# A transformer block on one core: small loads alone on one queue, three PSUM banks for the first products, mask rows copied at once, feed-forward weights loaded inside the loop

## The chip, the cores and the metric

The kernel runs on 1 core of one Trainium2 chip. Its engines work in parallel, each through its own list of instructions in program order, and they meet through semaphores: PE (TensorE, matrix products), DVE (VectorE), ACT (ScalarE), POOL (GpSimd), and SP (SyncE), which here only issues transfers (DMA). ACT can issue transfers too; SP and ACT each have a queue of their own. PSUM is the memory into which PE writes, 8 banks of 128 x 512 f32. The metric is the device time of one execution in microseconds (us), and the number that counts is the median over several runs.

## What is computed

The input x is 8 batches of 256 tokens with 128 channels. Everything is f32 unless it is said otherwise.

```python
styles = cond @ (affine_w / 8).T + affine_b                 # 8 x 128
dcoefs = rsqrt(sum((weight * styles)**2) + 1e-8)
y = clip(((x * styles) @ weight.T) * dcoefs + bias, -256, 256)
q, k = rope(y @ Wq.T + bq), rope(y @ Wk.T + bk)             # 16 heads of 8
v = y @ Wv.T + bv
x = x + softmax(causal(q @ k.T / sqrt(8))) @ v @ Wo.T + bo
U = (cond @ W_dec + b_dec).reshape(8, 129, 30)              # a weight and a bias per batch
o = x @ (U @ V)[:, :-1] + (U @ V)[:, -1:]
x = x + gelu(o @ bin(w1).T + b1) @ bin(w2).T + b2           # bin(w) = mean|w| of a row * sign(w)
```

## The kernel before

It keeps channels on the partitions and handles one batch at a time. `B` = 8 batches, `L` = 256, `SLOTS` = 3.

**Front of a batch b.** `modulate(b)` (ACT) scales x by the style into `XM`. `y_product(b)` (PE) multiplies with the weight, `demodulate(b)` (ACT) scales into `Y1`, `clip(b)` (DVE) writes `Y`. `qk_product(b)` (PE) forms q and k, `take_qk(b)` (ACT) adds the biases into `QK`, `v_product(b)` and `take_v(b)` do the same for v into `VA`. All of these products go through one PSUM bank, `PIN`. Rope follows: a cosine product (`RC`), two sine products (`RS`) and their sum (`RP`), on DVE for batch 0, on POOL from batch 2 on, and shared for batch 1. `part1(b)` (ACT) rounds the sum to bf16, and `split` (DVE for batch 0, POOL after that) makes two further bf16 parts of the rest.

**Moving it into place.** On SP `store_parts(b)` writes the parts to DRAM (4 transfers of 128 KB), and `stack_rows(b)` reads them back, transposed, into the operands `QS[b % 3]` and `KS[b % 3]` (8 transfers of 64 or 128 KB, four for each half of the heads). Rows 48 to 127 of these operands hold constants for the causal mask; `set_rows(0)` and `set_rows(1)` (DVE) write them for slots 0 and 1, and `copy_rows` (issued by ACT) copies those of slot 0 into slot 2 by two transfers of 78 and 80 rows of 8 KB.

**Attention of a batch.** `scores_for_max(b, n)`, n = 0 to 11 (PE), computes scores with queries on the partitions into three banks `PSM`, and `reduce_max(b, n)` (DVE) takes their maxima. `split_max` (DVE), `turn_max` (PE, through a corner of `PIN`) and `take_max` (ACT) turn the maxima of half the heads into rows, and `place_max` (SP, 2 transfers of 4 KB) puts them into `QS`. Then `scores(b, u)`, u = 0 to 11 (PE), into three banks `PST`, `exponent(b, u)` (ACT) and `pv` (PE) into `POUT`. `take_out`, `turn_out`, `normalise`, `turn_heads`, `take_heads`, `out_product` and `residual` finish the batch into `X1`.

**The loop.** Every engine runs the loop `for s in range(B - 1)` with 12 ticks, written by hand in the same pattern: in tick t of round s PE does `scores_for_max(s + 1, t)` and `scores(s, t)`, with the end of batch s - 1 and the front of batch s + 3 put between them. After the loop come the last batch's scores, the products with the decoded weights, and the feed-forward part (`o2_product`, `h_product`, `f_product` on PE, `hidden` on ACT, `finish` on DVE).

**Side work.** `decode(n)` (PE) forms the decoder output of `cond` in four pieces, `take_decoded` (ACT) stores it, and `turn_decoded` (SP, in round 4) turns it through DRAM. `signs` and `mean_magnitudes` (ACT) prepare the feed-forward weights from `W12` and `W12N`.

**Loads.** SP issues seven small loads, in this order: `CONDAFF` (72 KB), `WVEC` (69.5 KB), x of batch 0 (128 KB), `WQKV` (192 KB), `ROWSB` (160 KB), `ROPE` (256 KB), x of batch 1 (128 KB). At the same time ACT issues six in `load_bulk`: `WDEC` (967.5 KB), x of batches 2 to 7 (768 KB), `MATS` (128 KB), `VDEC` (136 KB), `W12` and `W12N` (512 KB each). In the profile's names `W<-w` is the load of `W12`, and the tiles inside `PX` (`WDEC`, `W12N`, `ABS`) are shown as `PX`.

## Time and profile before

| | |
|---|---|
| median of 3 runs | 188.08 us (186.8 to 188.41) |
| the profiled execution, its own time | 186.44 us |
| its span in the trace | 184.6 us |
| mean granted TensorE clock | 0.952 of full |
| PE, DVE, ACT, POOL busy | 147.9, 102.5, 102.5, 59.1 us |

The span is what the trace covers; 1.84 us lie around it. Busy time is the time in which an engine executed, without the issuing of transfers and without waits. In the views below an engine's row gives, in brackets, the idle time just before and the event that ended it. `PIN`, `PSM`, `PST`, `POUT` are PSUM banks.

### The profile page before, as it was taken

The page shows a single profiled execution, that of the slowest core. Times are in us where ns is not written, and L with a number is a line of the kernel's source. Part 1 is how long each engine was busy: PE and PEld are TensorE (multiplying, and loading weights), DVE is VectorE, ACT ScalarE, POOL GpSimd, SP SyncE. Part 2 cuts the span into 40 slices and gives each one's busy share as a digit, 9 for nine tenths or more (in the row PEclk, how much of TensorE's full clock was granted, in tenths as well). Part 3 has the DMA queues.
Part 4 walks back from the last instruction along what each step waited for, and adds up shares of the span by engine and source line. Part 5 has one row for each costly group of instructions (what it writes and reads, how often), then busy time and mean ns, then how long its engine had stood idle before and what let it go on. Part 6 is the DMA issues. An engine that isn't in the chain of part 4 may idle for free.

```text
span 184.6 us, 4123 instructions
## 1 busy us (share of the span) xinstructions
PE 147.9 (80%) x1574; PEld 105.6 (57%) x1574; DVE 102.5 (56%) x200; ACT 102.5 (56%) x213; POOL 59.1 (32%) x60
## 2 busy tenths in 40 slices
PE   0224890099578999999999999579999999999992
PEld 0202340076466686886886987476889765454461
DVE  0105794086869488587685985764982502050253
ACT  3103354005799599596895976552875767444230
POOL 7000043206849638568388296050000000000000
PEclk9999998557999999999999999978999999999999
DMA  5980078557127354446382283452000000001013
GB/s 190 384 320 0 0 206 212 164 154 113 51 75 174 90 133 75 118 104 108 91 166 68 80 157 90 83 135 47 5 2 5 2 4 0 0 0 57 0 57 114
DMA packets 14801, 17.69 MB, mean 96 GB/s; under 512 B 2166, under 2 KB 12006, under 8 KB 14612
## 3 DMA queue, kind: packets, MB, share of 16 engines
q1 hardware_dynamic: 13830, 13.05, 28.8%
q10 hardware_dynamic: 952, 4.39, 7.4%
q8 instruction: 12, 0.20, 0.5%
q14 instruction: 7, 0.06, 0.1%
HBM read 10.64 MB, written 5.37 MB: 87 GB/s over the span
## 4 chain that ended last, share of the span: by engine, by line
PE 34%; POOL 28%; issue 18%; DMA 8%; ACT 4%; DVE 4%; SPq 3%; POOLq 0%; ACTq 0%
POOL RS L870 8%; PE PST L555 6%; PE PSM L573 6%; DMA X<-xT 5%; POOL REST L884 4%; POOL PARTS L890 4%; POOL RP L878 4%; POOL RC L863 4%; PE POUT L432 3%; ACT PARTS L689 3%; POOL PARTS L887 2%; PE PIN L543 2%; PE PSM L565 2%; PE PSM L555 2%; PE PST L409 2%
## 5 line engine op out<-in xcount | busy, mean ns | idle before, releaser
L972 DVE TENSOR_REDUCE MX<-PSM 128x2 f32<-128x512 f32 (+1 forms) x96 | 61.5, 683 | 30.0 <-PE PSM L379 29.4
L704 ACT ACTIVATE PX<-PST 128x512 f32<-128x512 f32 x96 | 52.2, 591 | 11.5 <-PE PST L410 8.8
L379 PE MATMUL PSM<-KS,QS 128*128 128x128 bf16 x256 | 35.4, 230 | 9.3 <-DMA KS<-parts 9.1
L379 PEld LDWEIGHTS PSM<-KS,QS 128*128 128x128 bf16 x256 | 22.2, 103 | 12.4 <-DMA KS<-parts 9.5
L863 POOL TENSOR_TENSOR RC<-QK,ROPE 128x512 f32<-128x512 f32 x7 | 9.9, 1417 | 47.6 <-ACT QK L682 47.6
L409 PE MATMUL PST<-QS,KS 128*128 128x128 bf16 x128 | 21.3, 221 | 3.7 <-DMA QS<-NM 2.9
L377 PE MATMUL PSM<-KS,QS 65*128 65x128 bf16 x128 | 22.6, 230 | 0.2 <-DVE MX L972 0.2
L432 PE MATMUL POUT<-PX,VA 128*32 128x256 f32 x256 | 20.4, 391 | 1.9 <-ACT PX L704 1.9
L410 PE MATMUL PST<-QS,KS 65*128 65x128 bf16 x128 | 21.3, 221 | 0.0
L682 ACT ACTIVATE QK<-PIN,WVEC 128x256 f32<-128x256 f32 x16 | 6.7, 470 | 16.6 <-PE PIN L353 16.3
L409 PEld LDWEIGHTS PST<-QS,KS 128*128 128x128 bf16 x128 | 12.3, 99 | 5.8 <-DMA QS<-NM 3.7
L870 POOL TENSOR_TENSOR RS<-QK,ROPE 64x512 f32<-64x512 f32 x12 | 15.3, 1279 | 0.9
L377 PEld LDWEIGHTS PSM<-KS,QS 65*128 65x128 bf16 x128 | 12.9, 103 | 2.5 <-DVE MX L972 1.6
L410 PEld LDWEIGHTS PST<-QS,KS 65*128 65x128 bf16 x128 | 12.6, 98 | 1.2
L415 PE MATMUL PST<-QS,KS 128*128 128x128 bf16 x128 | 12.7, 224 | 0.5 <-ACT PX L704 0.5
L435 PE MATMUL POUT<-PX,VA 128*32 128x128 f32 x256 | 12.8, 273 | 0.0
L730 ACT ACTIVATE NM<-PIN 16x256 bf16<-16x256 bf16 x16 | 5.8, 363 | 12.1 <-PE PIN L392 12.1
L435 PEld LDWEIGHTS POUT<-PX,VA 128*32 128x32 f32 x256 | 8.4, 111 | 5.8 <-issue 0.4
L555 PE MATMUL PST<-PX,SG1F 128*128 128x512 f32 x24 | 11.6, 597 | 0.0
L352 PE MATMUL PIN<-Y,WQKV 128*128 128x256 f32 x16 | 6.8, 512 | 5.8 <-DVE Y L941 5.8
L813 ACT ACTIVATE PX<-PST,WVEC,ALPHA 128x512 f32<-128x512 f32 x12 | 9.0, 777 | 4.0 <-PE PST L555 3.8
L573 PE MATMUL PSM<-PX,SG2F 128*128 128x512 f32 x24 | 11.1, 592 | 0.0
(95 smaller groups left out, 233.3 us busy)
## 6 DMA issues: line engine op xcount, KB each, us to landing
parts<-PARTS SPq DMA_DIRECT2D x32, 128.0 KB, 1.9
KS<-parts SPq DMA_DIRECT2D x16, 128.0 KB, 3.9
QS<-parts SPq DMA_DIRECT2D x16, 128.0 KB, 3.9
QS<-parts SPq DMA_DIRECT2D x16, 64.0 KB, 3.6
KS<-parts SPq DMA_DIRECT2D x16, 64.0 KB, 4.1
PX<-wdec ACTq DMA_DIRECT2D x1, 967.5 KB, 4.9
X<-xT ACTq DMA_DIRECT2D x1, 768.0 KB, 7.0
outT<-PX SPq DMA_DIRECT2D x3, 256.0 KB, 2.5
```

Of the source, the lines that this page charges most:

```text
L377: mm(out[:, at:at + P], QS[s][0:KST, h, q], KS[s][0:KST, h, 0:P], start=True, stop=True)
L379: m = mm(out[:, at:at + P], QS[s][:, h, q], KS[s][:, h, q], start=True, stop=True)
L409: mm(out[:, i * L:i * L + P], KS[s][:, h, 0:P], QS[s][:, h, 0:P], start=True, stop=True)
L410: m = mm(out[:, i * L + P:(i + 1) * L], KS[s][0:KST, h, 0:P], QS[s][0:KST, h, P:L], start=True, stop=True)
L432: mm(POUT[32 * j:32 * j + 32, cols:cols + L], values(b, 0, half, g, j), PX[:, px + g, j * L:(j + 1) * L], start=(g == 0), stop=False, skip ...
L435: m = mm(POUT[32 * j:32 * j + 32, cols + P:cols + L], values(b, 1, half, g, j), PX[:, px + 2, (4 * g + j) * P:(4 * g + j + 1) * P], start= ...
L555: mm(PH[n][:, :], SG1F[:, n * P:(n + 1) * P], O2[:, p % 2, :], start=True, stop=True) \
L573: m = mm(PF[p % 2][:, :], SG2F[:, n * P:(n + 1) * P], HS[p % 2][:, n, :], start=(n == 0), stop=(n == NF - 1))
L704: nc.scalar.activation(PX[:, 6 * (b % 2) + u // 2, 512 * (u % 2):512 * (u % 2) + 512], PST[(12 * b + u) % 3][:, :], ACT.Exp, scale=float(D ...
L863: pool.tensor_tensor(RC[:, :, :], QK[:, :, :], ROPE[:, 0, :].unsqueeze(1).to_broadcast([P, 2, L]), ALU.mult).then_inc(rope_cos, 1)
L870: pool.tensor_tensor(RS[o:o + 64, :, :], QK[a:a + 64, :, :], ROPE[a:a + 64, 1, :].unsqueeze(1).to_broadcast([64, 2, L]), ALU.mult) \
L972: v.tensor_reduce(MX[:, b % 2, t, h0:h0 + nh], PSM[(12 * b + n) % 3][:, :].rearrange("p (h k) -> p h k", h=nh), AX.X, ALU.max) \
```

## The change

- **Loads.** `WDEC` and x of batches 2 to 7 go to SP's queue, behind the seven small loads. ACT issues nothing at the start. `MATS`, `VDEC`, `W12`, `W12N` are issued by ACT in tick 0 of round 1 (`load_ffn`). `W12N` gets a tile of its own, and `ABS` lies in `FT`.
- **Banks.** `PFRONT` gives the products of batch 0 the bank `PIN`, those of batch 1 `PSM[1]` and those of batch 2 `PSM[2]`. `y_product(1)` and `y_product(2)` no longer wait for the batch ahead of them to leave `PIN`. `scores_for_max(0, 1)` and `(0, 2)` wait for `take_v(1)` and `take_v(2)` instead.
- **Order of the front.** On PE `y_product(1)` stands ahead of `v_product(0)`, and `qk_product(2)`, `v_product(2)` ahead of all scores. On ACT `demodulate(0)` stands ahead of `modulate(1)`, `copy_rows` right behind `take_qk(0)`, and `mean_magnitudes` moves to round 6. On DVE `clip(1)` moves ahead of the rope sum, `clip(2)` ahead of that of batch 1, and `set_rows(1)` behind it; `split_max(0, 0)` follows the ninth maximum instead of the sixth.
- **First maxima.** The first `place_max(0, 0)` is issued by ACT (`place_first_max`), right behind `take_max(0, 0)`.
- **Loop and end.** `signs` moves from round 0 to round 5, `modulate(s + 4)` from tick 8 to tick 11. On PE the second `pv`, `turn_out` and `turn_max` stand behind the tick's `scores_for_max`, and `out_product` moves from tick 6 to tick 9; `normalise` moves by one tick. The order after the loop is changed in a dozen places.

```diff
+        W12N = sb("W12N", [P, 2, F])
...
-        W12N = PX[:, 10, :].rearrange("p (s f) -> p s f", s=2)
-        ABS = PX[:, 11, 0:F]
...
+        ABS = FT[:, 1, :]
...
+        PFRONT = [PIN, PSM[1], PSM[2]] + [PIN] * (B - SLOTS)
...
             sp.dma_start(X[:, L:2 * L], xT[:, L:2 * L]).then_inc(in_x1, 16)
+            sp.dma_start(WDEC[:, :], wdec).then_inc(in_dec, 16)
+            sp.dma_start(X[:, 2 * L:], xT[:, 2 * L:]).then_inc(in_x, 16)
...
-                if 0 <= s + 1 < B:
+                if 0 < s + 1 < B:
                     place_max(s + 1, 0)
...
                 if b == 0:
                     pe.wait_ge(prep, 1)
-                else:
-                    pe.wait_ge(v_ready, b)
                 if b >= SLOTS:
+                    pe.wait_ge(v_ready, b if b > SLOTS else 1)
                     pe.wait_ge(m_sb, 2 * (b - SLOTS) + 2)
-                mm(PIN[:, 0:L], WM[:, :], XM[:, b % 2, :], start=True, stop=True).then_inc(y_psum, 1)
+                mm(PFRONT[b][:, 0:L], WM[:, :], XM[:, b % 2, :], start=True, stop=True).then_inc(y_psum, 1)
...
+                if b == 0 and n in (1, 2):
+                    pe.wait_ge(v_ready, n + 1)
...
-                    if tick == 9:
-                        turn_max(s + 1, 0)
+                    if tick == 9 and tail:
+                        out_product(s - 1)
                     scores_for_max(s + 1, tick)
...
+                    if tick == 3 and tail:
+                        turn_out(s - 1)
...
-                    if tick == 6 and tail:
-                        out_product(s - 1)
+                    if tick == 9:
+                        turn_max(s + 1, 0)
...
+            def place_first_max(half):
+
+                act.wait_ge(m_sb, half + 1)
+                for part in range(2):
+                    act.dma_start(QS[0][MROW + part:MROW + part + 1, 8 * half:8 * half + 8, :],
+                                  NM[8 * part:8 * part + 8, half, :]).then_inc(m_rows[0][half], 16)
...
+                    if tick == 0 and s == 1:
+                        load_ffn()
+                    if tick == 0 and s == 6:
+                        mean_magnitudes()
...
+                    if tick == 5 and s == 5:
+                        signs()
...
-                    if tick == 8 and s + 4 < B:
-                        modulate(s + 4)
...
+                    if tick == 11 and s + 4 < B:
+                        modulate(s + 4)
```

ACT at the start, before (line numbers of the kernel before; `XM` is `modulate`, `DEM` the square root of the demodulation, `Y` is `demodulate`, `QK` is `take_qk`, `VA` is `take_v`, `PARTS` is `part1`):

```order
L645 DMA PX<-wdec 128x1935
L646 DMA X<-xT 128x1536
...
L666 ACTIVATE XM<-X,STY 128x256 [waits prep,in_x0]
L754 ACTIVATE DEM<-DEM 128x8 [waits prep]
L666 ACTIVATE XM<-X,STY 128x256 [waits in_x1]
L674 ACTIVATE Y<-PIN,WVEC,DCO 128x256 [waits y_psum,prep]
L682 ACTIVATE QK<-PIN,WVEC 128x256 [waits qk_psum]
L682 ACTIVATE QK<-PIN,WVEC 128x256
L696 ACTIVATE VA<-PIN 128x32x8 [waits v_psum,va_set]
L674 ACTIVATE Y<-PIN,WVEC,DCO 128x256 [waits y_ready,y_psum]
L689 ACTIVATE PARTS<-RP 128x512 [waits rope_ready]
```

The same place of the changed kernel, with its own line numbers:

```order
L668 ACTIVATE XM<-X,STY 128x256 [waits prep,in_x0]
L763 ACTIVATE DEM<-DEM 128x8 [waits prep]
L676 ACTIVATE Y<-PIN,WVEC,DCO 128x256 [waits y_psum,prep]
L668 ACTIVATE XM<-X,STY 128x256 [waits in_x1]
L684 ACTIVATE QK<-PIN,WVEC 128x256 [waits qk_psum]
L684 ACTIVATE QK<-PIN,WVEC 128x256
L650 DMA QS<-QS 78x4096 [waits rows_set]
L651 DMA KS<-KS 80x4096
L676 ACTIVATE Y<-PSM,WVEC,DCO 128x256 [waits y_ready,y_psum]
L668 ACTIVATE XM<-X,STY 128x256 [waits y_psum,in_x]
L691 ACTIVATE PARTS<-RP 128x512 [waits rope_ready]
```

The wait for x of batch 1 (`in_x1`) now stands behind `demodulate(0)`, and two transfer issues, `demodulate(1)` and `modulate(2)` stand ahead of the first `part1`.

PE around the first scores, before (`L352`, `L353` are `qk_product(2)`, `L359` is `v_product(2)`, `L377`, `L379` are `scores_for_max(0, n)`):

```order
L344 MATMUL PIN<-XM,WVEC 128x256
L379 MATMUL PSM0<-KS0,QS0 128x128 x4
L379 MATMUL PSM1<-KS0,QS0 128x128 x4
...
L352 MATMUL PIN<-Y,WQKV 128x256
L353 MATMUL PIN<-Y,WQKV 128x256
L379 MATMUL PSM0<-KS0,QS0 128x128 x4
L379 MATMUL PSM1<-KS0,QS0 128x128 x4
L359 MATMUL PIN<-WQKV,Y 128x128 x2
```

PE of the changed kernel from the second `y_product` to the last product ahead of the scores:

```order
L346 MATMUL PSM1<-XM,WVEC 128x256
L471 MATMUL PST0<-PX,CONDAFF 16x512
L354 MATMUL PSM1<-Y,WQKV 128x256
L355 MATMUL PSM1<-Y,WQKV 128x256
L346 MATMUL PSM2<-XM,WVEC 128x256
L471 MATMUL PST1<-PX,CONDAFF 16x512
L361 MATMUL PIN<-WQKV,Y 128x128 x2
L471 MATMUL PST2<-PX,CONDAFF 16x512
L354 MATMUL PSM2<-Y,WQKV 128x256
L355 MATMUL PSM2<-Y,WQKV 128x256
```

All f32 products of batch 2 now stand ahead of the first scores, in a bank of their own.

## Rows read from the trace of the kernel before

**Rows 1.** The page's part 1: busy time of each engine, share, instructions.

```profile
PE 147.9 (80%) x1574; PEld 105.6 (57%) x1574; DVE 102.5 (56%) x200; ACT 102.5 (56%) x213; POOL 59.1 (32%) x60
```

**Rows 2.** Stretches (start:end, length), busy us by engine, granted clock, DMA share, GB/s.

```profile
48.65:60.10 11.45, 9.60 (x134) 7.74 (x136) 9.02 (x17) 10.87 (x23) 8.04 (x7) 1.00 0.49 120
60.10:72.80 12.70, 12.36 (x190) 10.14 (x186) 9.13 (x18) 9.88 (x23) 8.04 (x7) 1.00 0.48 108
...
117.90:121.16 3.26, 0.36 (x3) 0.01 (x1) 1.06 (x4) 0.10 (x1) 0.60 (x1) 1.00 0.17 46
...
139.80:181.24 41.44, 41.26 (x227) 24.41 (x226) 12.77 (x26) 21.30 (x34) 0.00 (x0) 1.00 0.05 20
```

**Rows 3.** The same view, stretches of the front, read for their transfers.

```profile
2.00:6.00 4.00, 0.00 (x0) 0.00 (x0) 0.00 (x0) 0.22 (x2) 1.84 (x7) 1.00 0.98 348
...
26.00:30.00 4.00, 1.76 (x6) 0.41 (x4) 3.73 (x4) 2.40 (x12) 1.84 (x1) 1.00 0.95 231
30.00:36.00 6.00, 0.00 (x0) 0.00 (x0) 0.00 (x0) 0.94 (x2) 2.92 (x3) 0.54 0.62 171
```

**Rows 4.** Timeline of the first 22 us: start, duration, engine, instruction [idle before].

```profile
1.16 0.42 SPq L243 DMA_DIRECT2D WVEC<-wvecs  x1
...
6.98 0.59 PE L332 MATMUL PIN<-CONDAFF 64*128 64x8 f32 x2 [6.98 <-DMA WVEC<-wvecs]
...
9.07 1.22 PE L344 MATMUL PIN<-XM,WVEC 128*128 128x256 f32 x2
...
13.96 0.51 ACT L666 ACTIVATE XM<-X,STY 128x256 f32<-128x256 f32 x1 [4.55 <-DMA X<-xT]
14.37 0.55 ACT L674 ACTIVATE Y<-PIN,WVEC,DCO 128x256 f32<-128x256 f32 x1
...
17.47 0.84 ACT L682 ACTIVATE QK<-PIN,WVEC 128x256 f32<-128x256 f32 x2 [2.55 <-PE PIN L353]
```

**Rows 5.** Timeline from 21.9 us to the first exponent.

```profile
21.91 0.62 ACT L689 ACTIVATE PARTS<-RP 128x512 bf16<-128x512 f32 x1
...
24.66 0.94 ACTq L654 DMA_DIRECT2D QS<-QS  x1
...
25.54 2.29 POOL L863 TENSOR_TENSOR RC<-QK,ROPE 128x512 f32<-128x512 f32 x1 [21.64 <-ACT QK L682]
...
26.27 0.34 SPq L280 DMA_DIRECT2D QS<-parts  x1
...
26.65 3.57 SPq L281 DMA_DIRECT2D KS<-parts  x1
...
36.90 1.03 PE L379 MATMUL PSM<-KS,QS 128*128 128x128 bf16 x8 [9.14 <-DMA KS<-parts]
...
39.66 0.42 SPq L281 DMA_DIRECT2D KS<-parts  x1
...
42.57 1.29 DVE L972 TENSOR_REDUCE MX<-PSM 128x4 f32<-128x512 f32 x2 [0.73 <-PE PSM L379]
...
44.54 2.48 DVE L972 TENSOR_REDUCE MX<-PSM 128x2 f32<-128x512 f32 x4 [0.69 <-PE PSM L379]
```

**Rows 6.** The transfers' list: issues by line, KB each, median us to landing.

```profile
KS<-parts SPq DMA_DIRECT2D x16, 64.0 KB, 4.1
...
CONDAFF<-condaff SPq DMA_DIRECT2D x1, 72.0 KB, 2.3
```

**Rows 7.** Timeline, ACT alone: the magnitudes' first and last, first exponent, signs, round 1.

```profile
26.55 0.30 ACT L742 ACTIVATE PX<-PX 128x128 f32<-128x128 f32 x1
...
28.38 0.19 ACT L745 ACTIVATION_READ_ACCUMULATOR PX<-PX 128x1 f32 x1
...
50.59 0.60 ACT L704 ACTIVATE PX<-PST 128x512 f32<-128x512 f32 x1
...
56.06 0.62 ACT L735 ACTIVATE SG1F<-W 128x512 f32<-128x512 f32 x1
...
62.66 0.37 ACT L730 ACTIVATE NM<-PIN 16x256 bf16<-16x256 bf16 x1 [1.69 <-PE PIN L392]
```

More of the change, by code:

```diff
@@ L485, in _ @@
             qk_product(1)
+            y_product(2)
             decode(1)
+            v_product(0)
+            decode(2)
+            qk_product(2)
             v_product(1)
-            decode(2)
-            y_product(2)
+            v_product(2)
             scores_for_max(0, 0)
@@ L510, in _ @@
                         pv(s - 1, 0, 0)
-                        pv(s - 1, 0, 1)
-                    if tick == 3 and tail:
-                        turn_out(s - 1)
                     if tick == 4 and front:
@@ L582, in _ @@
             pv(B - 2, 1, 1)
-            turn_max(B - 1, 1)
             scores(B - 1, 0)
@@ L586, in _ @@
             decode_weights()
+            turn_max(B - 1, 1)
             scores(B - 1, 2)
@@ L636, in _ @@
             f_product(2, 1)
+            h_product(3, 3)
             f_product(2, 2)
@@ L757, in _ @@
             load_root()
-            load_bulk()
             modulate(0)
             demodulation_root()
+            demodulate(0)
             modulate(1)
-            demodulate(0)
             take_qk(0)
-            take_v(0)
+            copy_rows()
             demodulate(1)
+            modulate(2)
             part1(0)
             take_qk(1)
-            modulate(2)
-            copy_rows()
-            take_v(1)
-            mean_magnitudes()
-            part1(1)
-            demodulate(2)
-            take_qk(2)
-            modulate(3)
+            demodulate(2)
+            modulate(3)
+            part1(1)
+            take_v(0)
+            take_qk(2)
+            take_v(1)
             take_v(2)
-            take_max(0, 0)
             take_decoded(0)
@@ L780, in _ @@
             take_decoded(2)
+            take_max(0, 0)
+            place_first_max(0)
             take_decoded(3)
@@ L797, in _ @@
                         take_v(s + 3)
-                    if tick == 7 and s == 0:
-                        signs()
-                    if tick == 8 and s + 4 < B:
-                        modulate(s + 4)
                     if tick == 9:
                         take_max(s + 1, 0)
+                    if tick == 11 and s + 4 < B:
+                        modulate(s + 4)
                     if tick == 11 and front:
@@ L817, in _ @@
             exponent(B - 1, 0)
+            take_out(B - 2)
+            exponent(B - 1, 1)
             take_max(B - 1, 1)
-            exponent(B - 1, 1)
-            take_out(B - 2)
             exponent(B - 1, 2)
@@ L833, in _ @@
             hidden(0, 1)
-            take_out(B - 1)
             hidden(0, 2)
             hidden(0, 3)
+            take_out(B - 1)
             hidden(1, 0)
             hidden(1, 1)
+            hidden(1, 2)
             take_heads(B - 1)
-            hidden(1, 2)
             hidden(1, 3)
@@ L1040, in _ @@
             reduce_max(0, 5)
-            split_max(0, 0)
             reduce_max(0, 6)
@@ L1044, in _ @@
             reduce_max(0, 8)
+            split_max(0, 0)
             reduce_max(0, 9)
@@ L1054, in _ @@
                         clip(s + 3)
-                    if tick == 3 and tail:
+                    if tick == 4 and tail:
                         normalise(s - 1)
```

65 lines of the change are left out of this document (30 added, 35 removed).

## The prediction, written before the changed kernel ran

> **What bounds the kernel now.** I read the busy shares first. PE is the busiest engine, with 80% of the span [rows 1]. Then the stretches tell where the other 20% lie. A round of the loop takes 12.70 us with PE busy for 12.36, and the end from 139.80 us on has 41.26 busy of 41.44 [rows 2]. There only less PE work would help. Round 0 is different: 11.45 us, PE 9.60, ACT 10.87, so ACT sets the pace [rows 2]. One stall stands at 117.90, with 3.26 us in which SP is busy elsewhere [rows 2]. The rest of PE's idle time is in the front: its first scores start at 36.90 and its first instruction at 6.98 [rows 4, 5]. So what is to be gained lies ahead of 50.59, where the first exponent starts [rows 7]. The reader should look there for what ended each wait: the load of `WVEC` (6.98), the x of batch 1, which holds ACT for 4.55 us although batch 0 is ready (13.96), and the transfers of `stack_rows(0)` (36.90) [rows 4, 5].
>
> **Step 1, the small loads.** `WVEC` is issued at 1.16 and PE starts at 6.98 [rows 4]; in that time the transfer engines run at a share of 0.98, mostly with the large loads of ACT [rows 3]. `CONDAFF`, of the same size and ahead of it, needed 2.3 us [rows 6]. Alone on the queue I give `WVEC` these 2.3: PE starts at 3.5. The other bound is no gain, 6.98.
>
> **Step 2, batch 0 up to `demodulate(0)`.** From PE's start to the end of `y_product(0)` it takes 9.07 + 1.22 - 6.98 = 3.3 us [rows 4]; the path is unchanged. `demodulate(0)` could have started at 10.3 but started at 14.37 because `modulate(1)` stood ahead of it. Now: 3.5 + 3.3 = 6.8, which is 7.6 earlier. Swapping the two on ACT alone gives 14.37 - 10.3 = 4.1 of that.
>
> **Step 3, up to `part1(0)`.** 21.91 - 14.37 = 7.5 us [rows 4, 5]. Between the end of `take_qk(0)` (18.31) and `part1(0)` lie 3.6 us of DVE work. ACT must now fit in two issues (0.94 at most each), `demodulate(1)` (0.55) and `modulate(2)` (0.51), 2.9 us together [rows 4, 5]. It fits, so I keep 7.5: `part1(0)` at 14.3. `modulate(2)` waits for x of batches 2 to 7, now the last load on SP's queue. By the shapes the small loads are 1.03 MB and the two large ones 1.78 MB. From 2 us on at 348 GB/s [rows 3] they end at 2 + 3.0 + 5.1 = 10.1. With the small ones at 231 GB/s, the rate of the small transfers at 26 us [rows 3], they end at 11.6. `modulate(2)` needs them by about 13.
>
> **Step 4, the parts to DRAM.** From `part1(0)` to `stack_rows(0)` 26.27 - 21.91 = 4.4 us [rows 5], kept: 18.7.
>
> **Step 5, `stack_rows(0)`.** Before, it took 36.90 - 26.27 = 10.6 us; the second issue alone was held for 3.57, since the two copies of `copy_rows` (158 rows of 8 KB, 1.29 MB) had been issued from 24.66 on [rows 5]. Now they are issued near 11. At 171 to 231 GB/s, the rates while they ran before [rows 3], they take 7.6 to 5.6 us and are gone by 17 to 19, about when `stack_rows(0)` starts. Undisturbed, the four transfers of the first half cost four issues of 0.42 and 4.1 us of landing [rows 5, 6]: 5.8. First scores at 24.5, 12.4 earlier than 36.90. The bound with no relief is 10.6, so 4.8 less.
>
> **Step 6, first scores to first exponent.** 50.59 - 36.90 = 13.7 us [rows 5, 7]. Twelve maxima and their turning stay. DVE's two waits for PE, 0.73 and 0.69 [rows 5], come from the products of batch 2, which now lie ahead: 1.4 less. `place_first_max` on ACT saves SP nothing here but keeps SP free for `store_parts(2)`. The later `split_max(0, 0)` costs nothing as long as its rows arrive before the twelfth maximum is turned. First exponent at about 36.8, 13.8 earlier. What is late next is batch 1: its operands follow `store_parts(1)` and are wanted about 8 us after the first scores; before they had over 9 us from the start of its stacking at 39.3 (the row at 39.66 is its second issue [rows 5]), now about 6. I take no wait, and price one below.
>
> **Step 7, round 0.** Two sign activations of 0.62 leave it [rows 7]. ACT had 10.87 of 11.45, PE is at 9.60. I take 1.0; the bounds are 0 and 1.2.
>
> **Step 8, ACT work put into the loop.** In tick 0 ACT waits 1.69 us for PE's `turn_max` behind four `pv` [rows 7]. Four issues (0.42 to 0.94 each, 1.7 to 3.8 us; I take 2.3) are 0.6 over it, and the magnitudes (26.55 to 28.57, 2.0 us [rows 7]) 0.3 over it. `signs` falls into round 5 next to the 3.26 stall [rows 2]: 0. Cost 0.9, bounds 0 and 4. The feed-forward loads, 1.32 MB by shape, take 5.7 us at 231 GB/s; a round leaves half of the transfer time free, 6.6 us [rows 2]. `MATS` goes first and is wanted three ticks later: no wait.
>
> **Step 9, the order of loop and end.** PE's idle time is 0.34 a round, 0.2 in the whole end [rows 2]. At most 1.4 over four rounds; I take 0. The stall at 117.90 depends on batch 7's rope and on `turn_decoded`, which move together: unchanged.
>
> **Sum.** 12.4 + 1.4 + 1.0 - 0.9 = 13.9 us. Against the profiled execution's own time, 186.44 - 13.9 = 172.5. The median of the runs shown lies 1.64 above that execution, so I give 188.08 - 13.9 = 174.2.
>
> **Rivals.**
> - *The small loads do not fill the engines.* Packets of 0.5 to 1 KB could run slower than the 231 GB/s above. For it: only the mixed stretch shows 348 [rows 3]. Against it: 171 to 231 GB/s were moved at shares of 0.62 to 0.95 [rows 3]. At 171 GB/s x of batches 2 to 7 lands at 2 + 6.0 + 5.1 = 13.1, right when it is wanted: up to 0.5 us, 174.7. The Trainium skill (DMA: Bandwidth & Descriptors, section Bandwidth) gives 138 GB/s for a transfer of 64 KB and advises 1 MiB a transfer; by an estimate from that figure the loads would end near 14.6 and the time would be about 175.8. No row shows that rate.
> - *Batch 1 comes late.* `set_rows(1)` (DVE) now runs beside `split(1)` (POOL). POOL's cosine product took 2.29 us at 25.54, beside just these copies of DVE, where its usual round has 8.04 us for seven such instructions [rows 2, 5]. If `split(1)` loses 1.2 to 2.5 us so, PE waits in tick 0 of round 0 for about 1 to 2: 175 to 176.5.
> - *The change does not do what it says at the start.* `WVEC` lands no sooner than 6.98, because something other than the large loads held it. For it: only that `CONDAFF` was ahead. Then step 2 gives 4.1 instead of 7.6: 177.7.
> - *The loop gains.* PE's 0.34 a round vanishes and the issues are hidden: 174.2 - 1.4 - 0.9 = 171.9.
> - *Slower than before: the copies hold ACT.* `copy_rows` stands on ACT ahead of all that batch 0 and 1 still need, and SP's issue was once held for 3.57 us [rows 5]. ACT has 3.6 - 2.9 = 0.7 us to spare; each us beyond that delays `part1(0)`. The kernel gets slower once ACT is held for 14.6 us, that is if 1.29 MB went at 88 GB/s; the slowest stretch with copies shows 171 [rows 3]. At the 3.57 of the row it costs 2.9 and gives 177.1. The Trainium skill (DMA: Bandwidth & Descriptors, section Back-pressure in remote DMA) says of another kind of transfer that stalled writes hold the same engine's other queues as well; if that held here, `store_parts(0)` would be late too, near the 177 just given.
>
> **How the numbers follow.** The main case, 172.5 to 175.5, gets 0.52; late batch 1 up to 177 0.15; slow small loads 0.06; the start unchanged 0.07; ACT held by some us (about 177) 0.06; the loop gains 0.12; slower than before 0.02. The likeliest is 174.2. The range 170.5 to 178.5 takes in the cases on both sides but the last, and some of what steps 5 and 8 leave open. About 1% is what a measurement of this kernel can tell from no change. Every case but the last lies far below 186.2: faster 0.97, within 1% 0.01, slower 0.02.
>
> **What would show it.** PE's first instruction near 3.5; `demodulate(0)` near 6.8; `part1(0)` near 14.3; `stack_rows(0)` issued near 18.7 with no issue over 1 us; first scores near 24.5; first exponent near 37; round 0 near 10.4 us; PE's idle time in rounds 1 to 4 still below half a us. I am wrong if the first scores come after 29, if PE waits for `KS` of batch 1, or if a round of the loop takes over 13 us.

## The result: 179.3 us where 174.2 was predicted, and the profile after

The changed kernel takes 179.26 us (median of 4 runs, 178.11 to 181.29) against 188.25 before: a ratio of 0.951, 95% interval 0.940 to 0.962. It is faster, as forecast, but by 9 us instead of 14, and lies outside the range. The profiled execution took 178.36 us, with a span of 176.6 and a mean granted clock of 0.932. An execution over 1.5% longer than the fastest of its kernel counts as slow: ratios and their intervals leave such executions out while medians keep them, and of e1, e12 and e14, whose profiled execution was a slow one, only the front of the trace is used.

Busy times from the page, to be held against [rows 1]:

```profile
PE 152.8 (87%) x1574; PEld 108.8 (62%) x1574; DVE 102.6 (58%) x200; ACT 103.5 (59%) x213; POOL 59.2 (34%) x60
```

PE has the same 1574 products and needs 4.9 us more for them. Milestones from the two timelines, in us (the cosine product is the first step of a batch's rope):

| start of | before | after | gained so far | predicted |
|---|---|---|---|---|
| `demodulate(0)` | 14.37 | 6.64 | 7.7 | 7.6 |
| `part1(0)` | 21.91 | 14.68 | 7.2 | 7.6 |
| `stack_rows(0)` | 26.27 | 22.12 | 4.2 | 7.6 |
| first scores | 36.90 | 27.03 | 9.9 | 12.4 |
| first exponent | 50.59 | 38.53 | 12.1 | 13.8 |
| cosine product, batch 4 | 67.37 | 55.91 | 11.5 | 14.8 |
| cosine product, batch 5 | 80.10 | 69.59 | 10.5 | 14.2 |
| cosine product, batch 7 | 105.55 | 95.06 | 10.5 | 14.2 |
| products with decoded weights | 139.73 | 130.36 | 9.4 | 13.9 |
| end of the span | 184.6 | 176.6 | 8.0 | 13.9 |

The front, from the changed kernel's timeline (start, duration, instruction, idle time before); it answers to [rows 4, 5]:

```profile
3.27 0.59 PE L335 MATMUL PIN<-CONDAFF 64*128 64x8 f32 x2 [3.27 <-DMA WVEC<-wvecs]
...
6.64 0.56 ACT L676 ACTIVATE Y<-PIN,WVEC,DCO 128x256 f32<-128x256 f32 x1 [0.94 <-PE PIN L346]
...
9.83 1.40 ACTq L650 DMA_DIRECT2D QS<-QS  x1
...
14.26 0.51 ACT L668 ACTIVATE XM<-X,STY 128x256 f32<-128x256 f32 x1 [1.73 <-DMA X<-xT]
14.68 0.61 ACT L691 ACTIVATE PARTS<-RP 128x512 bf16<-128x512 f32 x1
...
16.51 1.64 DVE L1023 TENSOR_TENSOR PARTS<-REST,PARTS 128x512 bf16<-128x512 f32 x1
...
16.88 2.63 SPq L264 DMA_DIRECT2D parts<-PARTS  x2
...
22.12 0.34 SPq L283 DMA_DIRECT2D QS<-parts  x1
...
27.03 0.99 PE L383 MATMUL PSM<-KS,QS 128*128 128x128 bf16 x8 [4.09 <-DMA KS<-parts]
```

The start came as predicted. What was lost up to there is in two places: ACT waited for x of batches 2 to 7, and the parts of batch 0 took from 14.68 to 22.12, 7.4 us where 4.4 were kept. Stretches of the same trace (columns as in [rows 2]):

```profile
2.00:4.00 2.00, 0.59 (x2) 0.50 (x2) 0.02 (x1) 0.22 (x2) 1.85 (x7) 1.00 0.71 135
4.00:6.00 2.00, 1.27 (x4) 1.00 (x4) 0.95 (x5) 0.71 (x2) 0.00 (x0) 1.00 1.05 316
6.00:8.00 2.00, 0.86 (x3) 0.35 (x2) 0.76 (x2) 0.56 (x1) 0.00 (x0) 1.00 0.62 103
8.00:10.00 2.00, 2.00 (x5) 1.28 (x5) 1.80 (x2) 0.75 (x2) 0.00 (x0) 1.00 0.97 398
...
36.90:43.18 6.28, 5.92 (x54) 5.25 (x55) 2.98 (x6) 5.14 (x11) 2.92 (x4) 0.69 0.32 90
43.18:55.91 12.73, 11.61 (x180) 9.51 (x178) 9.64 (x21) 9.55 (x22) 8.05 (x8) 1.00 0.73 207
55.91:69.59 13.68, 12.34 (x184) 10.11 (x183) 9.54 (x22) 10.26 (x23) 8.05 (x7) 1.00 0.46 110
69.59:82.32 12.73, 12.31 (x184) 10.06 (x183) 9.64 (x22) 10.19 (x23) 8.05 (x7) 1.00 0.47 108
...
107.40:110.70 3.30, 0.04 (x1) 0.05 (x2) 1.07 (x4) 0.97 (x3) 0.67 (x1) 0.75 0.18 45
110.70:130.43 19.73, 19.53 (x293) 15.79 (x293) 13.22 (x27) 13.46 (x34) 1.68 (x1) 0.87 0.20 44
130.43:173.10 42.67, 42.67 (x228) 26.08 (x228) 12.87 (x25) 21.53 (x34) 0.00 (x0) 0.96 0.05 19
```

Four things are to be seen. The small loads move at 103 to 316 GB/s up to 8 us, well below the 348 of [rows 3]. The start of round 0 has a clock of 0.69. One round is 0.95 us longer than its neighbours. And the stall of 3.3 us is still there, the clock behind it 0.87, the end's 0.96, where the end before had 1.00 and no more idle time [rows 2]. The rows behind the long round, and behind the one before it (ACT, SP and PE timelines):

```profile
48.56 0.63 ACT L691 ACTIVATE PARTS<-RP 128x512 bf16<-128x512 f32 x1 [1.21 <-POOL RP L890]
48.56 0.59 ACTq L654 DMA_DIRECT2D MATS<-mats  x1
...
50.13 0.47 ACTq L657 DMA_DIRECT2D W12N<-w12n  x1
51.36 0.37 ACT L732 ACTIVATE NM<-PIN 16x256 bf16<-16x256 bf16 x1 [1.69 <-PE PIN L396]
```

```profile
51.16 1.60 SPq L264 DMA_DIRECT2D parts<-PARTS  x2
52.80 1.33 SPq L293 DMA_DIRECT2D QS<-NM  x2
56.77 0.26 SPq L277 DMA_DIRECT2D QS<-zeros  x1
```

```profile
62.44 0.40 PE L383 MATMUL PSM<-KS,QS 128*128 128x128 bf16 x4 [1.19 <-DMA KS<-parts]
```

ACT's four issues ended at 50.6, ahead of `take_max` at 51.36, so they cost nothing. But `store_parts(3)` was issued into these loads; its last issue ended at 52.76 and SP could start `stack_rows(3)` only at 56.77. PE then waited 1.19 us for `KS`. The 1.21 us for which ACT waits at `part1(3)` is the rope of POOL.

### The profile page after: what moved, and what is told of

It is laid out like the page before. It is cut to its first block, busy times and chain, and to the rows that moved or that the text cites. A ratio compares the mean times of both kernels' runs of the same rounds, so it can differ in the third digit from the quotient of the medians.

```text
span 176.6 us, 4121 instructions
## 1 busy us (share of the span) xinstructions
PE 152.8 (87%) x1574; PEld 108.8 (62%) x1574; DVE 102.6 (58%) x200; ACT 103.5 (59%) x213; POOL 59.2 (34%) x60
## 3 DMA queue, kind: packets, MB, share of 16 engines
q1 hardware_dynamic: 14086, 14.82, 33.1%
## 4 chain that ended last, share of the span: by engine, by line
PE 38%; POOL 25%; issue 13%; DMA 12%; SPq 4%; DVE 3%; ACT 3%; ACTq 1%; POOLq 0%
POOL RS L882 7%; PE PST L559 6%; PE PSM L577 6%; DMA X<-xT 6%; POOL REST L896 4%; POOL PARTS L902 4%; PE PSM L383 4%; POOL RP L890 4%; POOL RC L875 4%; PE POUT L436 3%; ACT PARTS L691 3%; PE PIN L547 2%; PE PSM L381 2%; POOL PARTS L899 2%; DMA KS<-parts 2%
## 5 line engine op out<-in xcount | busy, mean ns | idle before, releaser
L383 PE MATMUL PSM<-KS,QS 128*128 128x128 bf16 x256 | 37.6, 238 | 5.4 <-DMA KS<-parts 5.3
L383 PEld LDWEIGHTS PSM<-KS,QS 128*128 128x128 bf16 x256 | 23.0, 106 | 10.1 <-DMA KS<-parts 7.2
L413 PE MATMUL PST<-QS,KS 128*128 128x128 bf16 x128 | 22.6, 231 | 4.7 <-DMA QS<-NM 4.7
L381 PE MATMUL PSM<-KS,QS 65*128 65x128 bf16 x128 | 23.8, 237 | 0.0
L414 PE MATMUL PST<-QS,KS 65*128 65x128 bf16 x128 | 22.7, 232 | 0.0
L875 POOL TENSOR_TENSOR RC<-QK,ROPE 128x512 f32<-128x512 f32 x7 | 8.9, 1275 | 30.5 <-ACT QK L684 30.5
L732 ACT ACTIVATE NM<-PIN 16x256 bf16<-16x256 bf16 x16 | 5.9, 370 | 21.9 <-PE PIN L396 21.8
L381 PEld LDWEIGHTS PSM<-KS,QS 65*128 65x128 bf16 x128 | 13.5, 106 | 2.1 <-DVE MX L984 1.7
L414 PEld LDWEIGHTS PST<-QS,KS 65*128 65x128 bf16 x128 | 13.2, 103 | 1.0 <-issue 0.3
L896 POOL TENSOR_TENSOR REST<-RP,PARTS 128x512 f32<-128x512 f32 x7 | 8.4, 1194 | 13.7 <-ACT PARTS L691 13.7
L419 PE MATMUL PST<-QS,KS 128*128 128x128 bf16 x128 | 12.8, 227 | 0.0
L1082 DVE TENSOR_SCALAR PX<-PIN,BB 128x256 f32<-128x256 f32 x8 | 3.5, 480 | 10.8 <-PE PIN L547 10.8
```

Of the source, the lines that this page charges most:

```text
L381: mm(out[:, at:at + P], QS[s][0:KST, h, q], KS[s][0:KST, h, 0:P], start=True, stop=True)
L383: m = mm(out[:, at:at + P], QS[s][:, h, q], KS[s][:, h, q], start=True, stop=True)
L413: mm(out[:, i * L:i * L + P], KS[s][:, h, 0:P], QS[s][:, h, 0:P], start=True, stop=True)
L414: m = mm(out[:, i * L + P:(i + 1) * L], KS[s][0:KST, h, 0:P], QS[s][0:KST, h, P:L], start=True, stop=True)
L875: pool.tensor_tensor(RC[:, :, :], QK[:, :, :], ROPE[:, 0, :].unsqueeze(1).to_broadcast([P, 2, L]), ALU.mult).then_inc(rope_cos, 1)
```

## The experiments

The theory has four parts. The copies and slow loads cost 2.5 us up to the first scores (A). The feed-forward loads cost 0.95 (B). Round 0 was not paced by ACT's work alone but by POOL's rope too (E). The granted clock costs the rest (C). The rivals: the stores are slow for reasons of their own, the new order after the loop costs time, ACT's issues cost time. The runs of one kernel spread by 2 to 4 us, and e4 below, whose edit is worth 0.1 us by its trace, has a median 2.4 below that of the changed kernel. So effects below 3 us are read from steps in the traces, and where other traces have the same code in a step, their times are given too.

**e1, no copies.** DVE writes the mask rows of slot 2.

```diff
-                    sp.wait_ge(third_set, 32)
+                    sp.wait_ge(rows_set, 6)
...
             take_qk(0)
-            copy_rows()
...
                         split_max(s, 1)
+                    if tick == 0 and s == 0:
+                        set_rows(2)
```

> The changed kernel without the two transfers of copy_rows: DVE writes the mask rows of slot 2 itself (two more copies of 1.22 us, like set_rows(1)), right after the second split_max of batch 0. In the changed kernel store_parts(0) took 7.4 us from part1(0) (14.68) to the first issue of stack_rows(0) (22.12), where the kernel before took 4.4. Theory A, the copies, issued at 9.83 and 11.27, slow both the load of x for batches 2 to 7 (landed 14.26) and store_parts(0): then the load lands near 12.5, part1(0) starts near 13.8, stack_rows(0) near 18.3 and the first scores near 23.3 instead of 27.03; the median falls by 2 to 3 us to about 176.5. Rival B, the stores are slow for another reason (POOL's cosine product beside the third part, 1.64 us instead of 0.69, or the writes to DRAM themselves): stack_rows(0) still starts 7 us after part1(0), first scores at 26 or later, median 179 to 181 because DVE has 2.4 us more.

Median 177.02, 2.2 less than the changed kernel. `stack_rows(0)` started at 19.84 (22.12), the first scores came at 25.05 (27.03). Both are 1.5 to 1.8 us later than theory A expected, for two reasons. ACT still waited for x. And the third bf16 part of batch 0 (the last step of `split`) still took DVE 1.65 us, beside POOL's cosine product, so that 14.52 to 19.84 is 5.3 us and not 4.4:

```profile
14.11 0.51 ACT L668 ACTIVATE XM<-X,STY 128x256 f32<-128x256 f32 x1 [2.57 <-DMA X<-xT]
...
16.00 1.46 POOL L874 TENSOR_TENSOR RC<-QK,ROPE 128x512 f32<-128x512 f32 x1 [12.09 <-ACT QK L684]
...
16.35 1.65 DVE L1022 TENSOR_TENSOR PARTS<-REST,PARTS 128x512 bf16<-128x512 f32 x1
...
19.84 0.34 SPq L283 DMA_DIRECT2D QS<-parts  x1
```

So x is late without the copies too, and rival B is right about a part of the delay.

**e2, copies late.** `copy_rows()` stands behind `take_decoded(2)` instead of behind `take_qk(0)`.

> The changed kernel with copy_rows moved on ACT from behind take_qk(0) to behind the third take_decoded, near 23 us, when stack_rows(0) has just been issued. Theory A: x for batches 2 to 7 and store_parts(0) are fast again as without the copies (stack_rows(0) near 18.5, then ACT issues the copies near 20 to 23), and what the copies cost moves to stack_rows(0) or to store_parts(1) and stack_rows(1): first scores between 23.5 and 27, batch 1 later by 2 to 3 us, median between 177 and 180. Rival B: stack_rows(0) starts at 22 as it did, and the median rises by 1 to 3 us since the copies now meet stack_rows(0).

```profile
15.77 0.69 DVE L1023 TENSOR_TENSOR PARTS<-REST,PARTS 128x512 bf16<-128x512 f32 x1
...
18.31 0.33 SPq L283 DMA_DIRECT2D QS<-parts  x1
...
23.25 0.62 PE L383 MATMUL PSM<-KS,QS 128*128 128x128 bf16 x8 [1.02 <-DMA KS<-parts]
...
32.27 1.02 SPq L284 DMA_DIRECT2D KS<-parts  x1
...
40.88 0.60 ACT L706 ACTIVATE PX<-PST 128x512 f32<-128x512 f32 x1
```

With the copies out of the way `part1(0)` to `stack_rows(0)` takes 18.31 - 13.94 = 4.4 us, exactly the kernel before, and `stack_rows(0)` to the first scores 4.9. The prediction's 18.7 and 24.5 would have held. The copies then met `store_parts(1)`; `stack_rows(1)` started at 31.91 (30.41), and the first exponent came 2.35 us later than in the changed kernel. Median 179.93: the copies' cost moves, it does not go.

But e2 took away two things at once: in it POOL's cosine product started at 16.62, behind the third part, which took 0.69 us. Here are all traces that have the changed kernel's instructions up to `stack_rows(0)`, with or without the copies (e11, e12 and e14 have extra products right ahead of the first scores; times in us):

| | copies ahead | `modulate(2)` | third part | `part1(0)` to `stack_rows(0)` | first scores |
|---|---|---|---|---|---|
| changed kernel | yes | 14.26 | 1.64 | 7.4 | 27.03 |
| e3 | yes | 15.77 | 1.64 | 5.6 | 26.84 |
| e4 | yes | 14.54 | 1.64 | 6.2 | 25.73 |
| e6 | yes | 13.13 | 1.64 | 6.5 | 25.11 |
| e7 | yes | 14.47 | 1.64 | 7.3 | 27.11 |
| e11 | yes | 14.22 | 0.69 | 6.7 | 25.87 |
| e14 | yes | 15.78 | 1.64 | 7.6 | 28.30 |
| e1 | no | 14.11 | 1.65 | 5.3 | 25.05 |
| e2 | no | 13.53 | 0.69 | 4.4 | 23.25 |
| e5 | no | 13.14 | 0.69 | 4.4 | 23.31 |
| e8 | no | 12.84 | 0.69 | 4.4 | 23.05 |
| e12 | no | 13.25 | 0.69 | 4.4 | 24.43 |

The two causes come apart here. Without the copies the slow third part is worth 0.9 us (e1 against e2, e5, e8 and e12), and with a fast third part the copies are worth 2.3 (e11 against the same). Of the 3.0 us that the changed kernel lost here, 2.1 are the copies' and 0.9 the third part's. In the other traces with copies and a slow third part the copies are worth 0.3 (e3, where `part1(0)` came late, at 16.19) to 2.3. The table also shows how far one execution can stand for the kernel: in the changed kernel, e3, e4, e6 and e7, which are alike up to here, the first scores come between 25.11 and 27.11, and the changed kernel's trace is one of the two latest.

**e5, x on ACT's queue.** e1 with this edit:

```diff
-            sp.dma_start(X[:, 2 * L:], xT[:, 2 * L:]).then_inc(in_x, 16)
...
             modulate(0)
+            act.dma_start(X[:, 2 * L:], xT[:, 2 * L:]).then_inc(in_x, 16)
```

> The kernel e1_dve_rows (changed kernel, slot 2's mask rows written by DVE) with the load of x for batches 2 to 7 issued by ACT behind modulate(0) instead of by SP behind WDEC. In e1_dve_rows this load landed at 14.1 us although nothing else was to be moved, and modulate(2) waited 2.57 us for it. Theory: the one queue of SP does not keep the transfer engines busy (226 to 251 GB/s in the first 10 us of the changed kernel, 348 before with two queues). Then x lands near 11 to 12, modulate(2) starts at 12.9 without a wait, part1(0) at 13.8 instead of 14.5, first scores near 24.3 instead of 25.05. Rival: the engines are the limit and the order of service is the same; x lands at 13.5 to 14.5 and nothing moves, or the small loads are slowed and demodulate(0) starts after 7.5.

```profile
13.14 0.51 ACT L667 ACTIVATE XM<-X,STY 128x256 f32<-128x256 f32 x1 [1.32 <-DMA X<-xT]
```

x landed 1 us earlier than in e1, not 2 to 3. `part1(0)` at 13.86 came as expected (13.8), the first scores came 1 us earlier, at 23.31 (24.3), since the third part took 0.69 here. The median, 177.38, did not fall below that of e1. The theory of the expectation is out: from 2 to 8 us 193 GB/s were moved, where e1 had 196 on the one queue. Whether the gain of 1 us at x is the queue's is not settled either, since x moved by 2.6 us between traces with the same loads and copies (13.13 in e6, 15.77 in e3).

**e3, feed-forward loads spread.** `W12` goes to tick 0 of round 3, `W12N` to tick 0 of round 4.

```diff
             def load_ffn():
...
-                act.dma_start(W12[:, :, :], w12).then_inc(in_ffn, 16)
-                act.dma_start(W12N[:, :, :], w12n).then_inc(in_ffn, 16)
...
                         load_ffn()
+                    if tick == 0 and s == 3:
+                        act.dma_start(W12[:, :, :], w12).then_inc(in_ffn, 16)
+                    if tick == 0 and s == 4:
+                        act.dma_start(W12N[:, :, :], w12n).then_inc(in_ffn, 16)
```

> The changed kernel with the two large feed-forward loads taken out of round 1: MATS and VDEC stay there, W12 (512 KB) is issued in tick 0 of round 3, W12N in tick 0 of round 4. In the changed kernel the step from the cosine product of batch 4 to that of batch 5 took 13.68 us where the other rounds take 12.73, and PE waited 1.2 us for KS. Theory: the 1.3 MB of loads slow stack_rows(3); then this step becomes 12.7 to 12.9, and no other round rises above 12.9 since each gets only 0.5 MB at once; 0.9 us less in all. Rival: ACT's four issues delayed take_max and place_max, and the loads themselves are hidden: then the step stays at 13.2 or more, as two issues remain, and rounds 3 and 4 rise by 0.2 to 0.5 each.

The steps from cosine product to cosine product are 12.72, 12.72, 12.74, 12.73 us where the changed kernel had 12.73, 13.68, 12.73, 12.74. In its trace SP starts `stack_rows(3)` 2.8 us earlier than in the changed kernel (56.77):

```profile
54.01 0.36 SPq L277 DMA_DIRECT2D QS<-zeros  x1
```

Five further traces with the loads in round 1 (e2, e4, e5, e6, e7) have a step of 13.3 to 14.4 us in this place, and e8, with the loads spread, 12.74. B is shown, and its rival, ACT's issues, is out. Median 176.76.

**e6, part1(3) behind the exponent.**

```diff
-                    if tick == 11 and front:
+                    if tick == 11 and front and s:
                         part1(s + 3)
                     exponent(s, tick)
+                    if tick == 11 and s == 0:
+                        part1(s + 3)
```

> The changed kernel with part1(3) moved on ACT from ahead of to behind exponent(0, 11), in round 0 only. Theory E: round 0 is not paced by ACT's work but by POOL's rope of batch 3, for which ACT waits 1.2 us at part1(3) with an exponent behind it that PE's pv needs; the kernel before had 1.0 us of the same wait, so that taking the signs out of round 0 could not shorten it. Then the step from the first exponent to the cosine product of batch 4 (17.4 us in the changed kernel) falls by about 1 us, less what stack_rows(2) takes over. Rival: ACT's total or the landing of stack_rows(2) is the bound, and the step stays within 0.3 us.

ACT's wait of 1.2 us is gone and the step from batch 3's cosine product to batch 4's fell from 12.73 to 12.51 us, in e8 below to 11.97. From the first exponent on, though, the step was 18.07 us instead of 17.4, since its first part ran at half clock for longer. Median 177.49. By the measure of the expectation it is a miss. The expectation also takes from the kernel before a wait that is not in its round 0: the 1.0 us stand ahead of `part1(2)`, at 48.38. Ahead of `part1(3)` ACT did not wait there at all:

```profile
58.55 1.28 POOL L878 TENSOR_TENSOR RP<-RC,RS 128x512 f32<-128x512 f32 x1
```

```profile
58.72 1.05 ACT L704 ACTIVATE PX<-PST 128x512 f32<-128x512 f32 x2
59.86 0.63 ACT L689 ACTIVATE PARTS<-RP 128x512 bf16<-128x512 f32 x1
```

POOL's rope sum ended at 59.83 and ACT's exponents at 59.77, so both paths ended together. From the cosine product to `part1(3)` the rope takes 5.38 us in both kernels. With 1.24 us of signs taken from ACT, ACT waited for 1.21 instead. So E is right about what held ACT, but what it is worth to move `part1(3)` is between 0.2 and 0.8, not settled closer.

**e4, the old order after the loop.** The lists of PE and ACT behind the loop are those of the kernel before.

> The changed kernel with the order after the loop, on PE and ACT, put back to that of the kernel before. From the first product with the decoded weights to the end of the span the kernel before took 44.8 us and the changed kernel 46.2, of which 133 to 136 us ran at half clock. Theory C, the clock: the order is worth nothing and the 1.4 us come from a granted clock of 0.5 in a stretch in which PE was busy; then this kernel shows 44.8 when no such stretch falls there and about 46 when one does, and its median equals that of the changed kernel within 1 us. Rival D, the new order itself costs it: 44.8 here at the same mean clock as the changed kernel, and the median falls by 1.4 us.

From the decoded weights to the end it took 172.6 - 127.73 = 44.9 us. That alone would fit rival D, and so would the median, 176.87, which fell by 2.4 where theory C has at most 1. The traces decide it. e2, with the new order, took 176.8 - 131.78 = 45.0, in an execution whose clock did not fall there, and e6, e7 and e8 took 44.9 to 45.0 in the same way. With a stretch at half clock in the end the new order takes 46.2 (the changed kernel, e3, e5), and the old order takes 46.3 (e10). The order is worth 0.1, the clock 1.2. Why the clock falls there in some executions and not in others is open. The mean clock of e4's profiled run is 0.970. Its front also shows the clock's other place. `y_product(3)` in the changed kernel, and here:

```profile
38.94 1.17 PE L346 MATMUL PIN<-XM,WVEC 128*128 128x256 f32 x2
```

```profile
36.78 0.65 PE L346 MATMUL PIN<-XM,WVEC 128*128 128x256 f32 x2
```

The same product takes 1.17 us at half clock (1.2 GHz) and 0.65 at full. First exponent to batch 3's cosine product: 4.65 us there, 3.88 here, 3.89 in the kernel before.

**e7, PE kept occupied in the stall.**

```diff
+                    if tick == 6 and s == 5:
+                        for _ in range(48):
+                            mm(PIN[:, 0:P], IDB, ROWSB[:, 0, :], start=True, stop=True)
                     scores(s, tick)
```

> The changed kernel with 48 extra bf16 products of 128 columns on PE in round 5, tick 6, into a free part of PIN that nothing reads; PE stands idle there for 3.3 us waiting for the rows of place_max(5, 1). They take about 2.6 us at full clock and 5.2 at half. Theory C: the idle time is followed by a granted clock of 0.5 from about 109 to 115.5 us, which costs 1 to 1.3 us of the 35.3 us between the cosine product of batch 7 and the products with the decoded weights (34.2 before). With the extra products the clock stays at 1.0 there, the step becomes 34.3 to 34.6 and the median falls by 0.7 to 1.3. Rival: the step stays at 35.2 or more, and then mean_magnitudes in round 6 or the order is its cause, not the clock.

```profile
107.00:111.00 4.00, 3.70 (x61) 3.34 (x58) 2.52 (x7) 2.46 (x6) 0.00 (x0) 1.00 0.20 43
111.00:115.00 4.00, 3.26 (x47) 2.90 (x48) 2.60 (x5) 2.55 (x6) 2.26 (x1) 1.00 0.63 147
```

The clock stays at 1.00. From batch 7's cosine product to the decoded weights it takes 33.1 us. The changed kernel had 35.3 there, with the clock at 0.5 for about 7 us behind the stall; e2, e4 and e6, with shorter stretches, had 34.5 to 34.6. So the extra products are worth 1.4 to 2.2 us in this step, more than expected. From there to the end it takes 45.0 (46.2), without a stretch at half clock; but e2, e4 and e6 had none either, without extra products. Median 175.91, 3.35 less, and its four runs lie within 0.8 us where those of the changed kernel spread over 3.2. That the products are worth 3.35 us is not shown by it: the ratios to the kernel before are 0.933 here, 0.935 in e4 and 0.932 in e6, and these two have no such products.

**e13, the same in the kernel before.**

> The kernel before with the same 48 extra products in PE's stall of round 5 as e7_keep_clock. In its trace the granted clock was 0.5 only from about 122.9 to 126 us, behind the stall, and full in the rest. If the kernel before paid less for the clock than the changed one, it gains 1 us or less here (median 187 to 188), where e7_keep_clock gained 3.4. If it gains 3 us too (near 185), both kernels pay the same and the clock explains nothing of the shortfall of the prediction.

Median 187.45 (12 runs) against 187.95 (16 runs), ratio 0.996, interval 0.993 to 1.000. The kernel before paid 0.5 us for the same stall, at the edge of what the interval tells from nothing; in its profiled execution the step from batch 7's cosine product to the decoded weights is 34.4 us (34.2), with a full clock behind the stall. The expectation is wrong in saying that the clock of the kernel before was full in the rest: it was 0.54 from 30 to 36 us [rows 3] and 0.73 from the first scores to the first exponent. That the clock behind the stall is a part of the shortfall rests on the changed kernel's own steps, 35.3 against 34.5 and 33.1.

**e11 and e14, the clock in the front.** Extra products of the same kind: 56 ahead of the first scores, 5 behind each `scores_for_max`, 16 behind `decode(3)`; e14 adds 24 ahead of `scores(0, 0)`.

> The kernel e7_keep_clock (changed kernel with 48 extra products in PE's stall of round 5) with further extra products of the same kind in the front: 56 in PE's wait for stack_rows(0), 5 behind each of the first eleven scores_for_max, 16 behind decode(3). Nothing reads them. Theory C: in the changed kernel the granted clock is 0.5 from about 26.5 to 40 us and round 0 starts at half speed; kept at 1.0, the step from the first exponent to the cosine product of batch 3 falls from 4.65 us to the 3.9 of the kernel before, the median by 0.7 to 1 below that of e7_keep_clock (175.9), so 175 to 175.3. Rival: DVE and POOL pace that step and the clock does not matter there: 4.6 again, or longer by the extra products' own time, and a median of 176 or more.

> The kernel e11_keep_clock_both with 24 further extra products of 128 columns right ahead of scores(0, 0), into a bank that nothing reads, so that PE has no idle time of 1.6 us there. Theory C: y_product(3) then takes 0.65 us instead of 1.17 and the step from the first exponent to the cosine product of batch 3 is 3.9 to 4.2 us instead of 5.3 (e11_keep_clock_both) or 4.65 (changed kernel); the extra products themselves delay the first exponent by up to 1 us, so the median lies between 175.5 and 177. Rival: the step stays above 4.6 with the clock at 1.0, and something else than the clock sets it.

e11 gives no answer: PE still waited 1.60 us for the rows of the maxima, the clock fell at 38.2, and `y_product(3)` took 1.17 us again; the step was 5.3 us, the median 177.28. In e14 the clock is 1.00 up to 44 us, `y_product(3)` takes 0.65 and the step 4.21, as theory C has it. The whole kernel gained nothing by it: median 177.33, ratio to the kernel before 0.933, as for e7. From the first scores to the first exponent it took 12.0 us (11.5), so the extra products took back what they gave. At the start of round 0 half clock costs about 0.8 us, and these runs did not win it back.

**e9 and e10, single parts on the kernel before.** e9 swaps two lines on ACT; e10 changes only the loads, and where signs and magnitudes stand.

```diff
-            modulate(1)
             demodulate(0)
+            modulate(1)
```

> The kernel before with one edit: on ACT demodulate(0) stands ahead of modulate(1). By the prediction's step 2 that alone is worth 4.1 of its 7.6 us: demodulate(0) at 10.3 instead of 14.37. What would take part of it back: WQKV, ROPE and ROWSB share the transfer engines with the large loads and landed 8 to 10 us after their issue, ROPE near 13.6, so that the rope of batch 0 waits for it. Then demodulate(0) starts at 10.3 but part1(0) only near 19 (21.91 before), and the first scores and the median gain 2.5 to 3 us instead of 4.

> The kernel before with only its loads changed as in the changed kernel: WDEC and x of batches 2 to 7 behind the small loads on SP, the feed-forward loads in round 1, signs in round 5, mean_magnitudes in round 6; one PSUM bank and the old order of the front, with copy_rows where it was. Expected: demodulate(0) behind modulate(1) at 9.5, 4.9 earlier; the copies still meet stack_rows(0) and hold SP's issue for some us, so the first scores come 4.5 to 5 us earlier (near 32); round 1 loses 0.9 to the feed-forward loads; the median falls by 3 to 4 us. Rival: with nothing else in the way the loads alone bring 7 us, and banks and order bring little.

e9: `demodulate(0)` 10.61, `part1(0)` 18.79, first scores 34.32, median 184.51 against 187.71. The milestones held; the ratio, 0.989 with an interval of 0.983 to 0.996, is 2.0 us and not 2.5 to 3. Step 2's 4.1 us become 3.8 at `demodulate(0)`, 3.1 at `part1(0)`, 2.6 at the first scores. e10: `demodulate(0)` 9.20, first scores 30.64, 6.3 us earlier and better than expected, median 184.79, ratio 0.989 again (0.985 to 0.994). Its trace kept 4.3 of the 6.3 at batch 7, behind a long round of 13.66, and 3.0 at the end, where its clock fell. Each alone gives about 2 us, and the changed kernel 9. The rest is left for the banks, the order of the front and the combination; no run has these without the loads, so their share is not shown.

**e8, all together.** e5, e3 and e6 in one, and on SP the store of the decoded rows in round 1 and its read in round 2:

```diff
                 if s == B - 4:
-                    turn_decoded()
...
+                if s == 1:
+                    store_decoded()
+                if s == 2:
+                    turn_decoded()
```

> The changed kernel with everything put together: slot 2's mask rows by DVE, x of batches 2 to 7 on ACT's queue, W12 and W12N loaded in rounds 3 and 4, part1(3) behind exponent(0, 11), and turn_decoded taken out of round 4 on SP (its store to DRAM in round 1, its read in round 2), so that place_max(5, 1) is not held up and PE's stall of 3.3 us in round 5 goes. If the causes add: 2.2 for the copies, 0.7 for the load, 0.9 for the feed-forward loads, 0.5 to 1 for part1(3), 3 for the stall and about 1 for the clock behind it: 179.3 - 9 = about 170. If they hide one another, 172 to 175. A median above 176 would say that the stall or the front only moves elsewhere.

Median 168.39 (167.65 to 170.16), ratio to the kernel before 0.897, interval 0.889 to 0.905. The stall is gone: SP issues `place_max(5, 1)` as soon as the stores of batch 7 are issued.

```profile
99.02 1.60 SPq L263 DMA_DIRECT2D parts<-PARTS  x2
100.67 1.33 SPq L292 DMA_DIRECT2D QS<-NM  x2
```

From batch 7's cosine product to the decoded weights it takes 29.8 us (35.3), and the clock is full from 39 us on; at the first exponent, 35.52, it is still 0.5. The median fell by 10.9 where the causes add up to 9.

**e12, e8 with extra products in the front.**

> The kernel e8_all with the extra products of the front (16 ahead of the first scores, 5 behind each of the first eleven, 16 behind decode(3)). In e8_all the granted clock was 0.5 from about 25 to 37 us and the step from the first exponent to the cosine product of batch 3 took 5.35 us, 1.5 more than in the kernel before. Theory C: with the clock at 1.0 this step falls to 3.9 to 4.3 and the median to about 167.2 from 168.4. Rival: the step is set by DVE's copies for slot 2 (2.4 us in tick 0 of round 0) and stays above 5; the median stays at 168.4 or rises.

The step came down to 4.20 us (5.35 in e8), as theory C has it, but the first exponent came at 37.26 instead of 35.52, and the median rose to 170.46. 0.6 of these 1.7 us were there at `part1(0)`, ahead of all extra products. e8 is the best version.

## Why the prediction was wrong, point by point

- **Step 1** held: PE starts at 3.27 (3.5).
- **Step 2** held: `demodulate(0)` at 6.64 (6.8). The swap alone, 4.1 in the prediction, is 3.8 there by e9.
- **Step 3**, "they end at 10.1 ... 11.6": wrong in size. x landed at 14.26. I had taken the small loads at 231 to 348 GB/s; they went at 135, 316 and 103, on average 185 over 6 us. My lowest bound, 13.1, was too early as well, and in traces with the same loads x came between 13.13 and 15.77. The Trainium skill (DMA: Bandwidth & Descriptors, section Bandwidth) gives 138 GB/s for 64 KB, from which 14.6 was estimated. The trace is near the 14.6 by luck: its small loads went at 185 GB/s and not at 138, and 2 + 5.6 + 5.1 makes 12.7; the copies, issued from 9.83 on, and the time from a load's last byte to its landing, 0.5 to 0.9 us in e2 and e5, stood in neither sum. It cost 0.4 us at `part1(0)`.
- **Step 4**, "4.4 us, kept": this is the step that failed most. It took 7.4 us, and without the copies and with a fast third part 4.4 (e2, e5, e8). The sum priced the copies against `stack_rows(0)`, said that they would be gone by 17 to 19, and took nothing for `store_parts(0)`, which lies inside that time; only the rival on the copies named it. The copies are worth 2.1 of the 3.0 us. The other 0.9 is a second thing that the step left out: the third part on DVE met POOL's cosine product of batch 1 and took 1.64 us instead of 0.69. The prediction had seen this kind of meeting, but only for batch 1. What the rival cites from the same page's section Back-pressure in remote DMA is said there of another kind of transfer. The trace agrees in so far as stores on SP's queue were late while copies of ACT's queue ran; how the one holds the other no run shows. ACT itself was held for 1.40 us at the first issue.
- **Step 5** held in mechanism and was better in size: 4.9 us from `stack_rows(0)` to the first scores (5.8).
- **Step 6** was better: 11.5 us instead of 12.3, though at half clock.
- **Step 7** failed: "ACT had 10.87 of 11.45, PE is at 9.60" was read as ACT alone setting the pace. The second path, POOL's rope, ended in the same tenth of a us (59.83 against 59.77), so the 1.24 us taken from ACT became a wait of 1.21. The gain of 1.0 did not come. 0.8 us more were lost there by half clock.
- **Step 8** failed in the part that I called hidden: "a round leaves half of the transfer time free". The loads came all at once, at a share of 1.0, onto the stores of batch 3 (0.95 us, e3). ACT's issues, priced at 0.6, cost nothing.
- **Step 9** was right on the order: rounds 2 and 3 last 12.73 us, as before, and the order after the loop 0.1. It left out the clock: 0.8 us behind the stall and 1.2 in the end. No step has a term for it, although [rows 3] show 0.54 from 30 to 36 us.
- **Rivals.** Slow small loads came true at 0.4 us, priced at up to 0.5. Batch 1 was not late, although POOL's `split(1)` was slowed as feared. ACT was held by the copies only 1.4 us for the first issue.

The shortfall of 5.9 us in the profiled executions is thus: 2.5 up to the first scores, 0.8 given back up to the exponent, 1.6 in round 0 (0.8 of it clock), 0.35 more than priced in round 1, 0.8 by the clock behind the stall, 1.4 in the end (1.2 of it clock), and small ones. It is that of one execution: with the same front the first scores of e6 came 0.6 us later than predicted and not 2.5, and the 1.2 in the end are missing in e2, e4, e6, e7 and e8.

## What to carry to other kernels

When a large transfer is moved earlier, list every transfer that is issued while it runs, small stores on the critical chain above all; "gone by the time X starts" is not enough. Before a busy engine is called the bound, look for a second path that ends at the same moment: time taken from the first only turns into a wait for the second. And a stall on PE can cost more than its own length: with the stall of 3.3 us removed (e8) the step around it fell by 5.5. Remove it, or fill it, and read the granted clock of the stretch behind it. Before a difference of a us or two is given to an edit, compare the same step in every trace in which its code is unchanged.
